# The second weight of the conditioning in seven buffers and three visits instead of five and five

**Profiler page.** The page is one execution under the profiler, slowest core; times in us unless marked ns, Lnnn a source line. Parts: engine busy times, 40 slices in busy tenths (PEclk is TensorE's granted clock), DMA queues, the critical chain, the costliest instruction groups (busy, mean ns, idle before and its releaser), DMA issues.

```text
span 288.1 us, 3828 instructions
## 1 busy us (share of the span) xinstructions
PE 283.4 (98%) x1376; PEld 222.7 (77%) x1376; DVE 227.2 (79%) x345; ACT 170.3 (59%) x260; POOL 18.1 (6%) x35
## 2 busy tenths in 40 slices
PE   8999999999999999999999999999999999999994
PEld 8875666557688888888888888888888888888783
DVE  3989969926477899994699987766787999977972
ACT  4658765421473639774548765633785587853771
POOL 5000000000230203000202000020000000000000
PEclk9999999999999999999999999999999999999999
DMA  6997899889043211589412589301125143271105
GB/s 185 369 422 280 355 387 365 349 324 362 0 148 107 111 76 73 187 280 380 174 73 100 194 261 412 131 1 73 64 105 197 74 164 130 88 276 73 45 30 218
DMA packets 13409, 55.05 MB, mean 191 GB/s; under 512 B 1616, under 2 KB 1616, under 8 KB 11088
## 3 DMA queue, kind: packets, MB, share of 16 engines
q1 hardware_dynamic: 10800, 45.64, 42.1%
q10 hardware_dynamic: 2592, 9.18, 7.9%
HBM read 38.03 MB, written 16.78 MB: 190 GB/s over the span
## 4 chain that ended last, share of the span: by engine, by line
PE 97%; DVE 1%; issue 0%; ACT 0%; POOL 0%; ACTq 0%; POOLq 0%
PE tile L1487 33%; PE tile L1456 23%; PE tile L1376 7%; PE aux L1309 6%; PE acc L1241 5%; PE tile L1273 4%; PE tile L1422 4%; PE tile L1256 3%; PE spare L1309 3%; PE acc L1309 3%; PE tile L1212 2%; PE aux L1295 1%; PE aux L1219 1%; PE aux L1392 1%; PE acc L1295 1%; PE spare L1295 1%
## 5 line engine op out<-in xcount | busy, mean ns | idle before, releaser
L1487 PE MATMUL tile<-xs,qs 128*128 128x512 f32 x420 | 97.4, 390 | 0.0
L1487 PEld LDWEIGHTS tile<-xs,qs 128*128 128x128 f32 x420 | 78.7, 188 | 16.9 <-issue 0.6
L1456 PE MATMUL tile<-xs,qs 128*128 128x512 f32 x288 | 68.2, 390 | 0.0
L1456 PEld LDWEIGHTS tile<-xs,qs 128*128 128x128 f32 x288 | 54.1, 188 | 11.2
L986 DVE TENSOR_TENSOR xs<-stream,xs 128x1024 fp32r<-128x1024 f32 x33 | 39.9, 1221 | 10.3 <-ACT xs L522 10.0
L522 ACT CAST xs<-stream 128x1024 fp32r<-128x1024 f32 x33 | 34.3, 1049 | 4.6 <-ACT stream L576 2.1
L591 ACT ACTIVATE stream<-tile,dts 128x512 f32<-128x512 f32 x40 | 26.6, 685 | 12.1 <-PE tile L1487 11.9
L576 ACT ACTIVATE stream<-tile,dts 128x512 f32<-128x512 f32 x24 | 16.4, 688 | 27.9 <-PE tile L1456 27.9
L1055 DVE TENSOR_TENSOR qs<-base,qs 128x512 fp32r<-128x512 f32 x38 | 25.0, 684 | 4.1 <-ACT qs L551 4.1
L1091 DVE SCALAR_TENSOR_TENSOR stream<-tile,dts,stream 128x512 f32<-128x512 f32 x30 | 21.9, 746 | 6.1 <-PE tile L1487 4.3
L551 ACT CAST qs<-base 128x512 fp32r<-128x512 f32 x38 | 22.3, 620 | 4.3 <-DVE base L1151 1.9
(11 more groups left out here) (171 smaller groups left out, 323.2 us busy)
## 6 DMA issues: line engine op xcount, KB each, us to landing
stream<-in_w2u SPq DMA_DIRECT2D x13, 1024.0 KB, 7.9
stream<-in_xT SPq DMA_DIRECT2D x21, 512.0 KB, 4.7
out<-stream ACTq DMA_DIRECT2D x17, 512.0 KB, 2.6
out<-stream SPq DMA_DIRECT2D x14, 512.0 KB, 3.0
xr<-in_xT SPq DMA_DIRECT2D x11, 512.0 KB, 4.5
xr<-in_w2u SPq DMA_DIRECT2D x3, 1024.0 KB, 6.3
w1s<-in_w1n SPq DMA_DIRECT2D x4, 256.0 KB, 5.2
base<-in_wm SPq DMA_DIRECT2D x1, 1024.0 KB, 8.4
```

The source lines that it names most:

```text
L1456: last = nc.tensor.matmul(tiles[o][:], q_slot(b, cc)[:, u, cols], x_slot(b, (h, cc // 2))[:, v, cc % 2], start=cc == 0 and (u, v) == (0, 0 ...
L1487: last = nc.tensor.matmul(tiles[bank + m][:], q_slot(b, q)[:, u, cols], x_slot(b, x)[:, v, k], start=opens and k == 0 and (u, v) == (0, 0) ...
```

**Timings so far.**

| | before |
|---|---|
| median of 3 runs, us | 289.87 (289.29 to 290.27) |
| profiled execution: its own time, us | 289.85 |
| profiled execution: span, us | 288.1 |
| PE busy, us (share of the span) | 283.4 (98%) |
| DVE busy | 227.2 (79%) |
| ACT busy | 170.3 (59%) |
| PE's share of the chain that ended last | 97% |
| PE's waits for another engine, as listed | 1.0 us in all, at the start |
| granted TensorE clock, mean | 1.0 |

**Task.**

```python
# first layer
ae = layernorm(cond, ln_g, ln_b)
h = gelu(ae @ w1 + b1)
xw = h @ w2 + b2                       # [8, 8192]
x_a, x_b = split(xw, 2, axis=-1)       # each [8, 512, 8]
layer = base_layer + einsum('bdr,bkr->bdk', x_a, x_b)
x = x + (x + einsum('btc,bco->bto', x, layer))

# second layer
ys = cond * 512 ** -0.5
d = rsqrt((ys * ys) @ (weight * weight) + 1e-8)
out = x + einsum('bsi,io->bso', x * ys[:, None, :], weight) * d[:, None, :]
```

**Patch.** The number of places goes from five to seven. The two new ones are `base[:, 1]` and `base[:, 2]`, where the products of the pair and of batch 3 are written later; before that they hold operands of the first small products, so a load into them waits until the transposed product (`h_turned`) or the product itself (`h_done`) of the conditioning is through. A table says which unit goes where; the new places are used once, by units 5 and 6. The five visits become three: seven units behind the third group of batch 3, five behind the second step of the pair, four behind its fifth. The first loads of `x` wait for all 16 units instead of 15.

```diff
-STREAMS = 5
+STREAMS = 7
...
-W2_AFTER = {(1, 0): 3, (1, 2): 3, ("pair", 0): 3, ("pair", 2): 3, ("pair", 4): 4}
+W2_AFTER = {(1, 2): 7, ("pair", 1): 5, ("pair", 4): 4}
+
+W2_HOME = (0, 1, 2, 3, 4, 5, 6, 0, 1, 2, 3, 4, 0, 1, 2, 3)
...
-        streams = [stream[:, i] for i in range(4)] + [xr[:].rearrange("p c k n -> p (c k) n")]
+
+        streams = [stream[:, i] for i in range(4)] + [xr[:].rearrange("p c k n -> p (c k) n"), base[:, 1], base[:, 2]]
...
             def load_w2(unit):
-                at = unit % STREAMS
-                if unit >= STREAMS:
-                    sp.wait_ge(acc2_steps, unit - STREAMS + 1)
+                at = W2_HOME[unit]
+                if at in W2_HOME[:unit]:
+                    sp.wait_ge(acc2_steps, max(u for u in range(unit) if W2_HOME[u] == at) + 1)
+                elif at == 5:
+                    sp.wait_ge(h_turned, 1)
+                elif at == 6:
+                    sp.wait_ge(h_done, 1)
                 sp.dma_start(streams[at], w2u[unit]).then_inc(w2_loaded[at], 16)
...
-                    sp.wait_ge(acc2_steps, UNITS - 1)
+                    sp.wait_ge(acc2_steps, UNITS)
...
-                pe.wait_ge(w2_loaded[u % STREAMS], 16 * (u // STREAMS + 1))
+                pe.wait_ge(w2_loaded[W2_HOME[u]], 16 * W2_HOME[:u + 1].count(W2_HOME[u]))
                 for g in range(4):
-                    last = nc.tensor.matmul(acc2[32 * g:32 * g + 32, :], hz[:, u // 4, u % 4], streams[u % STREAMS][:, g, :],
+                    last = nc.tensor.matmul(acc2[32 * g:32 * g + 32, :], hz[:, u // 4, u % 4], streams[W2_HOME[u]][:, g, :],
                                             start=u == 0, stop=True, skip_group_check=True)
```

**Forecast.** TensorE was taken to bound the kernel; two visits fewer, with no new wait, save about 0.4 us: 289.87 - 0.4, given as 289.45 us, 8 times in 10 between 288.8 and 290.1 us; within 0.3% 0.83.

**After the run.** Change in run time: -0.37%.

The changed kernel took 288.77 us (median of 22 runs, 288.05 to 289.44), the kernel before 289.86 us beside it. The ratio is 0.9963 with a 95% interval of 0.9952 to 0.9975: faster by 0.7 to 1.4 us. The profiled execution itself took 288.68 us, its span is 287.0 us against 288.1 us.

A forecast was written before the change was run, and what follows sets the result against it.

The forecast's parts named there:

- the price of a visit: TensorE's w2 visits in batch 3 and the pair: 0.13 us each beside 0.86 us a unit, perhaps 0.1 us in the group ahead.
- my sum for two visits: Two visits fewer on TensorE: 2 x 0.13 = 0.26 us, with the second seam about 0.45 us; 0.4 us was taken off.
- TensorE's only wait is at the start: TensorE, busy 98% of the span, has one listed wait, 1.0 us at the start; losses could come only from new waits.
- my margins of over 2 us: Unit loads: five land by 46.5 us, wanted about 49; last four by 59 us, wanted about 61; 426 GB/s assumed earlier.
- The way to slower that I named: Loads at 289 GB/s, 3.6 us a unit: units 11 and 15 some 3 us late, about 292.5 us; slower given 0.08.

**Why the prediction was wrong.**

**The direction was right, the size was not.** I forecast 289.45 us, no measurable change more likely than not; the kernel took 288.77 us, just below the 288.8 us where my range began, and the interval of the ratio, 0.9952 to 0.9975, leaves out equality. The main cause of the gain is that TensorE goes to the `w2` units, and back to its groups of twelve matmuls, three times instead of five. Each such visit costs about 0.38 us at its edges, and two fewer are 0.77 us of the 0.98 us by which the part from batch 3's first group to the end of the pair became shorter (46.86 to 45.88 us). With the seven places (buffers) for the units kept and five visits put back, that part took 46.87 us, the whole gain gone (a wait for a late copy, told below, is in it again); with seven visits 47.49 us.

**The step that failed: the price of a visit.** I took it from the visit itself, 2.71 us for three units against 3.57 us for four, so 0.13 us beside the units, and added some 0.1 us for the group ahead. Those two terms hold: all visits together took 14.42 us before and 14.15 us after, 0.27 us less, and twelve matmuls ahead of a visit took 2.81 us where twelve in a long run take 2.72 us (84 took 19.04 us). The 2.93 us of batch 3's first group, which I also named, holds a slow start after a pause, with a visit behind it or without. The group behind a visit I put at nothing. It took 2.85 to 2.87 us: its second matmul came 0.33 us after the first instead of 0.227, and the next ten were slightly slow. So 0.13 + 0.09 + 0.14 = 0.36 us can be read from a visit and its two neighbours, and 0.38 us was measured by taking visits away, where my sum for two visits was about 0.45 us, of which I took 0.4, so 0.2 us each.

**The step that was missing: a wait that no list shows.** I wrote that TensorE's only wait is at the start. In the kernel before the third of the seven steps of the pair's product (batches 2 and 4) started 0.1 us late, because ScalarE's copy of the bank that it fills ended at about 47.85 us, and then needed some ten matmuls to get back to pace. The change puts a visit of five units just there. With the visit that stood behind the third step moved ahead of it, and nothing else changed in the kernel before, the part took 46.65 us instead of 46.86 us: 0.21 us.

**What held, and by how much.** No load made TensorE wait in the changed kernel, and the loads into the freed places were issued from 31.96 and 46.50 us as forecast (32 and 47). But my margins of over 2 us were wrong: the twelfth unit landed at about 48.3 us and the last at about 60.4 us, not by 46.5 and 59 us, only some 0.5 and 0.4 us before TensorE reached them. That no wait came of it was in part luck. After the gap in the traffic two slices of 2.75 us ran at 316 and 307 GB/s where I had reckoned with 426; whether that alone made the loads late is not shown. Nothing behind 68 us takes the gain back; the time from there to the last group is 196.3 us in both. The way to slower that I named, loads that come late, is real: with three visits and only the five old places TensorE waited 1.62 and 1.41 us for two loads, and the kernel was 1.4% slower than before.

**The two sums.** The 0.77 us is what lies between five visits without the late copy (46.65 us) and three (45.88 us), so with the 0.21 us it makes the 0.98 us of the two traces by its making. What stands by itself is the price of one visit: 0.38 us from single matmuls, and 0.40 us from four visits more. The medians differ by 1.09 us. The rest, 0.1 us, is within the interval and less than the start of this part scatters between executions (21.14 to 22.20 us in six profiles), so it isn't put down to the change.

**What to carry to other kernels.**

Where one kind of matmul is slipped between others (here visits to the 1 MB units of `w2`, between groups of twelve matmuls), price the edge from both neighbours: take the same group in a long run and subtract it from the group ahead and the group behind, not only from the visitor. Before such visits are merged, ask what each of them covers; one that stands on a late copy is worth more there than elsewhere. And a merged visit needs its operands at once: without the places to hold them, the waits and what followed them cost 6.33 us here, against the 0.98 us to be gained.

**What the runs showed of the hardware.**

- In the changed kernel the first matmul with 32 columns of weights came 0.32 us after the last one with 128, instead of the 0.227 us from one matmul to the next, and its weight load began only with it. Going back cost 0.12 us, and 0.1 us more for the second matmul. The Trainium skill, in "TensorEngine Tiling (Array Packing)", Key Properties, states that a change of tiling mode drains TensorE. The 0.32 us above fits it; the trace shows the longer step, not what the array does in it. Neighbouring groups with different tiles, both with 128 columns, keep the step of 0.23 us (39.62 to 39.84 us), and a later group of matmuls with 64 columns starts with the same 0.32 us (70.47 to 70.78 us). No run changed the number of columns alone.
- The slow start of a group is not the visit's alone. Behind a visit, behind the late copy and behind a pause ahead of batch 3's first group the second matmul came 0.31 to 0.34 us after the first, and the next ten every 0.224 to 0.237 us, before the pace of 0.227 us was back.
- With three visits and only the five old places, waits of 1.62 and 1.41 us within 5 us were followed by a stretch of 4 us at half the granted clock (0.50, 10 matmuls), with matmuls every 0.43 us. The part up to the end of the pair grew by 6.33 us against the changed kernel. The two listed waits are 3.03 us of it; at half the clock the unit behind the second wait took some 0.9 us more and the next group 2.0 us more.
- A wait of about 0.1 us does not show as idle time of TensorE, since the recorded end of a matmul lies 0.16 us behind the start of the next (0.39 us long, every 0.227 us). It shows as a weight load that begins late: in the kernel before, 0.33 us after the end of the one before it.
